# Moving the SBUF start addresses of the matmul operands of a fused language-model kernel

### What is the reference?

```python
xp = x @ W_in_l.T                       # 256 -> 2 * 512
x_in, x_gate = jnp.split(xp, 2, axis=-1)
u = _silu(causal_conv4(x_in))           # 4 taps per channel, plus bias
_, hs = scan(h = 0.95 * h + 0.05 * (u @ WB.T))    # 64 states
y = (hs @ WC.T + Dv * u) * _silu(x_gate)
z = y @ Wo.T + x
x = (z - mu) * rsqrt(var + 1e-05) * g + b
...
h = h + attention(layernorm(h))
h = h + fp8_dense(layernorm(h))
```

### Which lines change?

Every tile that a matmul reads gets a lane, a remainder of its start address by 128: 0 for tiles loaded as weights, 64 for tiles that are streamed. Where the running address has another remainder, an unused tile of up to 124 bytes is put in front. By the sizes in the listing, before the change `xh`, `xl`, `hs_*`, `yh`, `yl`, `wb_hl`, `wc_*` and `x_res` begin on a multiple of 128 bytes; `uh_all`, `ul_all`, `win_*`, `wo_*`, `qt`, `th`, `kt`, `qm` begin 96 bytes behind one, `zn` 32 behind. Every step inside these tiles from one operand to the next is a multiple of 128 bytes. No instruction is added or taken away.

```diff
+        used = [0]
+
+        def lined_up(stack, name, shape, dt, lane):
+
+            if lane is not None and used[0] % 128 != lane:
+                rest = (lane - used[0]) % 128
+                stack.enter_context(nc.sbuf_tensor(f"before_{name}", [P, rest // 4], F32))
+                used[0] += rest
+            used[0] += -(-4 * math.prod(shape[1:]) // 32) * 32
+            return stack.enter_context(nc.sbuf_tensor(name, shape, dt))
+
+        def sb(name, shape, dt=F32, lane=None):
+            return lined_up(ctx, name, shape, dt, lane)
...
-        ident = sb("ident", [P, P])
+        ident = sb("ident", [P, P], lane=64)
...
-        wb_hl = [sb(f"wb_hl{i}", [P, MC, 2 * N], F32R) for i in range(2)]
-        wc_h = [sb(f"wc_h{i}", [P, INNER], F32R) for i in range(2)]
-        wc_hl = [sb(f"wc_hl{i}", [P, INNER], F32R) for i in range(2)]
+        wb_hl = [sb(f"wb_hl{i}", [P, MC, 2 * N], F32R, lane=0) for i in range(2)]
+        wc_h = [sb(f"wc_h{i}", [P, INNER], F32R, lane=0) for i in range(2)]
+        wc_hl = [sb(f"wc_hl{i}", [P, INNER], F32R, lane=0) for i in range(2)]
...
-        xh = [sb(f"xh{i}", [P, KC, GT], F32R) for i in range(XB)]
-        xl = [sb(f"xl{i}", [P, KC, GT], F32R) for i in range(XB)]
+        xh = [sb(f"xh{i}", [P, KC, GT], F32R, lane=64) for i in range(XB)]
+        xl = [sb(f"xl{i}", [P, KC, GT], F32R, lane=64) for i in range(XB)]
...
-        yh = sb("yh", [P, MC, GT], F32R)
-        yl = sb("yl", [P, MC, GT], F32R)
-        hs_h = sb("hs_h", [P, GT], F32R)
-        hs_lh = sb("hs_lh", [P, GT], F32R)
+        yh = sb("yh", [P, MC, GT], F32R, lane=0)
+        yl = sb("yl", [P, MC, GT], F32R, lane=0)
+        hs_h = sb("hs_h", [P, GT], F32R, lane=64)
+        hs_lh = sb("hs_lh", [P, GT], F32R, lane=64)
...
-        zn = sb("zn", [P, TS, D])
+        zn = sb("zn", [P, TS, D], lane=0)
...
-        gain = sb("gain", [P, D])
+        gain = sb("gain", [P, D], lane=32)
...
-        qt = sb("qt", [P, 2, KC, T], F32R)
+        qt = sb("qt", [P, 2, KC, T], F32R, lane=64)
...
-        win_h, win_l = ([sb(f"win_{n}0", [P, KC, 2 * INNER], F32R)] for n in "hl")
-        wo_h, wo_l = ([None, sb(f"wo_{n}1", [P, MC, D], F32R)] for n in "hl")
+        win_h, win_l = ([sb(f"win_{n}0", [P, KC, 2 * INNER], F32R, lane=0)] for n in "hl")
+        wo_h, wo_l = ([None, sb(f"wo_{n}1", [P, MC, D], F32R, lane=64)] for n in "hl")
...
-                tiles.append(early_sb(f"win_{n}1", [P, KC, 2 * INNER], F32R))
+                tiles.append(early_sb(f"win_{n}1", [P, KC, 2 * INNER], F32R, 0))
...
-                tiles[0] = early_sb(f"wo_{n}0", [P, MC, D], F32R)
-            uh_all = early_sb("uh_all", [P, 2, MC, GT], F32R)
-            ul_all = early_sb("ul_all", [P, 2, MC, GT], F32R)
+                tiles[0] = early_sb(f"wo_{n}0", [P, MC, D], F32R, 64)
+            uh_all = early_sb("uh_all", [P, 2, MC, GT], F32R, 64)
+            ul_all = early_sb("ul_all", [P, 2, MC, GT], F32R, 64)
...
-        th = [sb(f"th{i}", [P, HC, GT]) for i in range(2)]
+        used[0] = mark
+        th = [sb(f"th{i}", [P, HC, GT], lane=64) for i in range(2)]
...
-        o = [sb(f"o{i}", [P, KC, T]) for i in range(2)]
+        o = [sb(f"o{i}", [P, KC, T], lane=0) for i in range(2)]
```

More of the change, by code:

```diff
@@ L15 @@
+import math
 from contextlib import ExitStack
@@ L59, in build @@
     with ExitStack() as ctx:
-        def sb(name, shape, dt=F32):
-            return ctx.enter_context(nc.sbuf_tensor(name, shape, dt))
+        used = [0]
[8 more added lines that the diff above has]
+            return lined_up(ctx, name, shape, dt, lane)
         def ps(name, shape, dt=F32):
@@ L111, in build @@
         scal = sb("scal", [P, 8])
-        fed = sb("fed", [P, 1])
         fold, qmask = sb("fold", [P, W]), sb("qmask", [P, 2])
@@ L136, in build, with early_sb @@
         rstd2, gain2, shift2 = sb("rstd2", [P, SEQS]), sb("gain2", [P, SEQS]), sb("shift2", [P, SEQS])
-        qt = sb("qt", [P, 2, KC, T], F32R)
+        qt = sb("qt", [P, 2, KC, T], F32R, lane=64)
         res = [zn[:, i] for i in range(2)]
-        win_h, win_l = ([sb(f"win_{n}0", [P, KC, 2 * INNER], F32R)] for n in "hl")
-        wo_h, wo_l = ([None, sb(f"wo_{n}1", [P, MC, D], F32R)] for n in "hl")
+        win_h, win_l = ([sb(f"win_{n}0", [P, KC, 2 * INNER], F32R, lane=0)] for n in "hl")
+        wo_h, wo_l = ([None, sb(f"wo_{n}1", [P, MC, D], F32R, lane=64)] for n in "hl")
         wqk_h, wqk_l = win_h[0][:, :, 0:2 * D], win_l[0][:, :, 0:2 * D]
         wv_h, wv_l = win_h[0][:, :, 2 * D:3 * D], win_l[0][:, :, 2 * D:3 * D]
+        mark = used[0]
         with ExitStack() as early:
-            def early_sb(name, shape, dt):
-                return early.enter_context(nc.sbuf_tensor(name, shape, dt))
+            def early_sb(name, shape, dt, lane):
+                return lined_up(early, name, shape, dt, lane)
             for n, tiles in (("h", win_h), ("l", win_l)):
-                tiles.append(early_sb(f"win_{n}1", [P, KC, 2 * INNER], F32R))
+                tiles.append(early_sb(f"win_{n}1", [P, KC, 2 * INNER], F32R, 0))
             for n, tiles in (("h", wo_h), ("l", wo_l)):
-                tiles[0] = early_sb(f"wo_{n}0", [P, MC, D], F32R)
-            uh_all = early_sb("uh_all", [P, 2, MC, GT], F32R)
-            ul_all = early_sb("ul_all", [P, 2, MC, GT], F32R)
+                tiles[0] = early_sb(f"wo_{n}0", [P, MC, D], F32R, 64)
+            uh_all = early_sb("uh_all", [P, 2, MC, GT], F32R, 64)
+            ul_all = early_sb("ul_all", [P, 2, MC, GT], F32R, 64)
             uh, ul = ([tile[:, i] for i in range(2)] for tile in (uh_all, ul_all))
-        th = [sb(f"th{i}", [P, HC, GT]) for i in range(2)]
+        used[0] = mark
+        th = [sb(f"th{i}", [P, HC, GT], lane=64) for i in range(2)]
         qm = [sb(f"qm{i}", [P, 2, KC, GT]) for i in range(2)]
@@ L160, in build @@
         h, hb = [sb(f"h{i}", [P, D]) for i in range(3)], [sb(f"hb{i}", [P, D]) for i in range(3)]
-        o = [sb(f"o{i}", [P, KC, T]) for i in range(2)]
+        o = [sb(f"o{i}", [P, KC, T], lane=0) for i in range(2)]
+        fed = sb("fed", [P, 1])
         banks = [ps(f"bank{i}", [P, 512]) for i in range(8)]
```

### What does the profiler show before the change?

One profiled execution on the slowest core, in us unless ns is written; L12 is line 12 of the kernel. 1 busy time (PEld: TensorE's weight loads), 2 busy tenths in 40 slices (PEclk: granted clock), 3 DMA queues, 4 the chain that ended last, 5 costly groups with the idle time before them and its releaser, 6 DMA issues.

```text
span 334.1 us, 9821 instructions; the slowest of 8 cores (330.8 to 334.1 us)
## 1 busy us (share of the span) xinstructions
PE 307.7 (92%) x3756; PEld 285.1 (85%) x3756; DVE 294.9 (88%) x691; ACT 232.1 (69%) x462; POOL 221.9 (66%) x202
## 2 busy tenths in 40 slices
PE   5689999999999999999999899999999998897954
PEld 5579999999999999999999789778777885696842
DVE  2487998999999999999999988799878999999793
ACT  2489997788878978987897955885746475461721
POOL 6677799898877879886888988767530642551230
PEclk9689999999999999999999999999999999999995
DMA  5876520310221011001000000000000000000011
GB/s 76 164 188 136 140 61 3 114 61 4 63 81 32 2 63 65 12 24 33 31 2 1 2 0 2 3 2 4 2 2 4 2 22 2 16 22 2 4 41 39
DMA packets 8382, 12.75 MB, mean 38 GB/s; under 512 B 1552, under 2 KB 4752, under 8 KB 8336
## 3 DMA queue, kind: packets, MB, share of 16 engines
q1 hardware_dynamic: 7952, 11.08, 13.3%
q0 software_dynamic: 384, 1.05, 1.3%
HBM read 11.07 MB, written 1.05 MB: 36 GB/s over the span
## 4 chain that ended last, share of the span: by engine, by line
PE 68%; DVE 13%; issue 11%; DMA 3%; ACT 3%; POOL 1%; POOLq 0%; DVEq 0%; ACTq 0%
PE bank L1238 30%; PE bank L1299 13%; PE bank L1254 4%; DMA emb<-in_tok_emb,idx 2%; PE bank L1270 2%; PE bank L1272 2%; PE bank L1287 2%; PE bank L1440 2%; PE bank L1322 2%; PE bank L1458 2%; PE bank L1474 2%; PE bank L1489 1%; DVE nmx L1064 1%; DVE u_all L963 1%; DVE lmax L1039 1%
## 5 line engine op out<-in xcount | busy, mean ns | idle before, releaser
L963 DVE SCALAR_TENSOR_TENSOR u_all<-bank,par,u_all 128x254 f32<-128x254 f32 (+2 forms) x192 | 77.5, 464 | 2.6 <-ACT u_all L626 2.3
L1238 PE MATMUL bank<-xh,win_h 128*128 128x256 f32 x288 | 60.9, 293 | 3.0 <-DVE u_all L963 1.5
L1238 PE MATMUL bank<-xh,win_l 128*128 128x256 f32 x288 | 58.3, 284 | 0.0
L1238 PE MATMUL bank<-xl,win_h 128*128 128x256 f32 x288 | 58.2, 284 | 0.0
L1238 PEld LDWEIGHTS bank<-xh,win_h 128*128 128x128 f32 x288 | 45.0, 193 | 4.8 <-issue 3.2
L429 POOL TENSOR_TENSOR ul_all<-u_all,uh_all 128x512 fp32r<-128x512 f32 x32 | 41.3, 1294 | 6.8 <-ACT u_all L645 6.7
L1238 PEld LDWEIGHTS bank<-xh,win_l 128*128 128x128 f32 x288 | 45.1, 192 | 0.0
L1238 PEld LDWEIGHTS bank<-xl,win_h 128*128 128x128 f32 x288 | 45.0, 192 | 0.0
L435 POOL TENSOR_TENSOR yl<-u_all,yh 128x512 fp32r<-128x512 f32 x32 | 41.1, 1294 | 2.2 <-ACT yh L568 2.1
L1299 PE MATMUL bank<-wo_h,yl 128*128 128x256 f32 x128 | 36.2, 282 | 0.0
L1299 PE MATMUL bank<-wo_l,yh 128*128 128x256 f32 x128 | 36.2, 282 | 0.0
(11 more groups left out here) (185 smaller groups left out, 853.8 us busy)
## 6 DMA issues: line engine op xcount, KB each, us to landing
win_raw<-in_win SPq DMA_DIRECT2D x7, 512.0 KB, 5.4
wo_raw<-in_wo SPq DMA_DIRECT2D x4, 512.0 KB, 4.3
wc_raw<-in_wc SPq DMA_DIRECT2D x8, 128.0 KB, 2.9
out<-zn SPq DMA_DIRECT2D x8, 128.0 KB, 1.7
win_raw<-in_win SPq DMA_DIRECT2D x2, 256.0 KB, 7.0
wb_raw<-in_wb SPq DMA_DIRECT2D x4, 128.0 KB, 4.5
win_raw<-in_wqk SPq DMA_DIRECT2D x1, 512.0 KB, 3.9
win_raw<-in_wv SPq DMA_DIRECT2D x1, 256.0 KB, 3.2
```

The source lines that it names most:

```text
L963: nc.vector.scalar_tensor_tensor(dst[:, :, n:T], src[:, :, 0:T - n], par[:, k_par, 4 * m + 3 - n:4 * m + 4 - n], dst[:, :, n:T], ALU.mult, ...
L1238: last = nc.tensor.matmul(outp, l(k), r(k), start=(n == 0), stop=(n == 3 * chunks - 1))
```

### How long did it take before?

| | |
|---|---|
| median of 3 runs | 335.18 us |
| profiled execution, its own time | 335.99 us |
| its span on the slowest core | 334.1 us |
| span of the 8 cores | 330.8 to 334.1 us |
| mean granted clock of the 8 cores | 0.976 to 0.985 |
| TensorE busy, matmuls | 307.7 us (92%) |
| TensorE busy, weight loads | 285.1 us (85%) |
| VectorE busy | 294.9 us (88%) |
| ScalarE busy | 232.1 us (69%) |
| GpSimd busy | 221.9 us (66%) |
| chain that ended last, TensorE's share | 68% |

### What was predicted before the run?

TensorE, without rest in the 16 steps, was taken as the bound. Saving 58 ns a step, 0.9 us over 16 steps, with nothing from attention, gave 335.2 - 0.9 = 334.3 us, range 327.5 to 336.6 us.

### Faster or slower?

The kernel now needs 0.76% less time.

The changed kernel takes 333.03 us (median of 22 runs) against 335.65 us for the kernel before (22 runs); the ratio is 0.9924, 95% interval 0.9908 to 0.9941. That is 2.6 us less. The profiled execution of the changed kernel took 334.22 us, with a span of 332.4 us on its slowest core.

A forecast was written before the change was run, and what follows sets the result against it.

The forecast's parts named there:

- only the distance of matmuls in the layers can change: Whole kernel: no instruction removed, only the distance between 256-column matmuls in the 16 steps matters; attention part gains nothing worth counting.
- hardly depends on the address: 256-column matmuls of the steps: all address pairings before stand within 1.7 ns, 118.3 to 120.0 ns.
- main case: Matmuls of the 16 steps: all pairings come to 118.3 ns, saving 58 ns a step, 0.9 us in all.
- fast rival: Steps: only 64 against 0 parts colliding reads; up to 12 us, 323 us, likelier 328 to 332; no chance of its own.
- slow rival: Input projection: weights moved from 96 to 0 take 120.0 ns, adding 1.3 us, 336.5 us; no chance of its own.

### Why was the prediction right in its direction and too small in its size?

**Main cause.** The kernel gained 2.6 us (335.65 to 333.03 us) because in the 16 steps of the layers, where TensorE has hardly a gap (busy 38.9 of the 40 us from 20 us on, and all of the 120 us after them), the distance between two matmuls of 256 columns shrank. It shrank because the streamed tiles (the operand that flows through TensorE) and the held tiles (the one loaded as weights) now start 64 bytes apart modulo 128. With both kinds at remainder 0, or both at 64, the distance was 120.0 ns (119.8 in the mean of the input projection), a step of the layers took 11.43 us, and the kernel 1.0028 and 1.0067 times the kernel before. With the two kinds 64 apart, at 64 and 0, at 0 and 64, or at 96 and 32, the distances were 117.8 and 113.3 ns, a step took 11.20, 11.21 and 11.19 us, and the kernel 0.9924, 0.9951 and 0.9939 times the kernel before. The kernel before had differences of 0, 32 and 96, means of 118.0 to 119.8 ns and a step of 11.35 us.

**The forecast.** 334.3 us in a range of 327.5 to 336.6; measured 333.03 us, inside the range. The forecast gain was 0.9 us and the measured one 2.6 us.

**That only the distance of matmuls in the layers can change: right.** From the first matmul of the layers to the last it was 195.8 us before and 193.6 after, and the part behind them stayed at 125.2 and 125.3 us.

**That the distance "hardly depends on the address": this is the term that was too small.** It was read from the pairings that the kernel before happened to have, and from block means. Those means stood within 1.7 ns, but the single distances of an output projection in the same trace ran from 116 to 125 ns. I let all 40 matmuls of a step outside the input projection come down to the best distance in sight, 118.3 ns, and gave the 48 of the input projection nothing: 58 ns a step, 0.9 us. Measured by kind, the 48 gained 0.9 ns each, the 24 of the output projection 3.1 ns, the 16 of the states 2.5 and 2.9 ns: 43 + 74 + 43 = 160 ns a step, 2.6 us over 16 steps. The measured step, 11.35 to 11.20 us, gives 150 ns.

The reason given for the choice of 118.3 ns, that it belongs to the pairing "with different remainders and streamed data on a multiple of 64", was half wrong: different remainders matter, the multiple of 64 does not, as streaming at 96 against weights at 32 gave the whole gain. So the main case got its direction from a pairing that merely looked best by 1.7 ns, and that part is luck; the pairing that counts, 64 against 0, stood in its fast rival.

**What was not in view was the second distance.** At 117.8 ns throughout, the gain would be 48 x 0.2 + 24 x 2.0 + 8 x 1.8 + 8 x 1.5 = 84 ns a step, or 1.3 us. On top of that, about 240 matmuls of the steps on each core ran at 113.3 ns, 4.5 ns under the others: 1.1 us. No row of the kernel before has this spacing, so it could not be read there. The timeline of TensorE in the changed kernel shows it at its onset and further on (start us, us, what):

```profile
160.92 0.28 PE L1313 MATMUL bank<-wo_h,yh 128*128 128x256 f32 x1
...
161.51 0.28 PE L1313 MATMUL bank<-wo_h,yl 128*128 128x256 f32 x1
...
163.55 0.28 PE L1313 MATMUL bank<-wo_h,yl 128*128 128x256 f32 x1
```

The first five distances of the block are (161.51 - 160.92) / 5 = 118 ns, the other 18 are (163.55 - 161.51) / 18 = 113.3 ns. What makes TensorE pass from one to the other was not tried and stays open. The stretches are not the same on every core.

**The fast rival, that streams and weight loads collide in all pairings of before and only 64 against 0 parts them: its direction came true, its size and its "only" did not.** The forecast for it was to reach VectorE's limit, 323 us, or part of the way, 328 to 332 us. VectorE was busy 56.1 of 60 us in one stretch as before, and 56.9 instead of 55.6 in the next, while TensorE had no gap in either; so TensorE still sets the pace. Nor is 64 against 0 the only pairing that does it: 0 against 64 and 96 against 32 do too. That it is a collision of reads is not shown (below).

**The slow rival, that the input projection would take over the 120.0 ns of the output projection because its weights came to lie at 0: it did not come about.** The distance goes with the difference of the two addresses and not with the weights' own: the same weights at 0 gave 119.8 ns with the stream at 0 and 117.1 ns with the stream at 64.

**The chances.** The most weight, 0.45, was on a change within 0.5%. The measured change is 0.76%, 0.59 to 0.92% by its interval; it had 0.40. The weight on "within 0.5%" came from taking the few distances of before for a floor.

**What is shown and what is argued.** Shown is that the difference of the remainders decides between 120.0 ns and 117.8 or 113.3 ns, that the streamed tiles' own address does not, and that padding alone does not. That the reads of the streamed operand and of the next weights get in each other's way is argued and not shown: it fits that in the trace a load of weights starts 1 to 5 ns after nearly every matmul does, but no run moved the loads in time. The Trainium skill, page "TensorE: Matmul & The Clock Gate", section "Step-by-step: what each phase is for", says that TensorE has two independent read ports of SBUF and that "Loading the next tile's weights doesn't steal SBUF read bandwidth from the running matmul." The runs here differ: with nothing but start addresses changed, the same matmuls were 113.3 to 120.0 ns apart, and what counted was how the addresses of the two operands stood to each other. So at this rate of one load a matmul the two operands are not independent for every address, wherever it is that they meet, and the measurement decides.

### What carries over to other kernels?

Where TensorE runs without a break and changes its weights at every matmul (here fp32r, 128x128 weights, 256 columns; nothing else was tried), the start addresses of its two operands are worth a look: put the streamed ones and the held ones 64 bytes apart modulo 128, whichever of the two lies lower, and not on the same remainder. Expect little: a step became 1.3% shorter against the kernel before, 2% against the worst layout, the kernel 0.76%; the part behind the layers, where TensorE has gaps, gained nothing (125.2 and 125.3 us). A distance that looks the same in all rows of a kernel is no floor when the rows differ from what the change makes: count which combinations the kernel really contains before calling a size small.

### What did the runs show of the hardware that was not expected?

- The distance of fp32r matmuls of 256 columns with a new set of weights each, at a granted clock of 1.00, depends on the start addresses: 120.0 ns at a difference of 0 (both at 0, both at 64), 117.8 or 113.3 ns at 64, and on average mostly between them at 32 and 96: 118.0 ns (stream at 0, weights at 96), 117.3 to 118.8 ns (32 and 0), 118.9 ns (64 and 96), 119.6 to 119.8 ns (96 and 0).
- At a difference of 32 or 96 most of these are means of a pattern and not a steady distance: 116, 123, 119, 121, 116, 125 ns in the output projection of the kernel before. With all tiles at one remainder nearly every distance is 119 to 121 ns, at a difference of 64 it is 117 to 119 or 113 to 114. The states out of the kernel before, both operands at 0 but with other pairings around them, had 119.3 ns and not 120.0, so the blocks beside a block seem to play a part; no run tried this.
- The remainder by 128 does not give the last nanosecond. With the input projection streamed at 64 against weights at 96, two layers had 118.2 ns and two 119.7, and the two sets of weight tiles differ in their distance from the streamed tiles counted by 256 (224 and 96 bytes). At 64 apart both 64 and 192 by 256 occur in the changed kernel, with 117.8 ns and stretches of 113.3 at either. In the kernels with all tiles at one remainder the difference is 0 by 256 too, so two operands 128 apart by 256 were not tried.
- With the operands 64 apart TensorE has two steady rhythms for the same instructions, 117.8 and 113.3 ns. About a sixth of the 256-column matmuls of the steps ran at the faster one (some 240 of 1,408 a core in the changed kernel). In the kernels with a difference of 0 and of 32 no stretch of 8 did.
- The other engines hardly noticed where their tiles lay: VectorE was busy 294.9 us before and 295.2 after, ScalarE 232.1 and 232.0, GpSimd 221.9 and 222.0. The subtraction on GpSimd that makes `ul_all` took 1,293 ns in the mean of all cores with its output at remainder 96 and 1,296 ns at 64.
